# Where VectorE scales and normalises the second four tiles of a fused two-layer kernel: in an attention slot, or between its copies of the opening

## What was changed

VectorE no longer scales and normalises quad 1 in half slot 4. It scales quad 1 after its second copy of keys in the opening, and normalises it between its two copies of odd value tiles. Each of the two now waits, for quad 1, until TensorE has turned the rows of quad 0 out of the same buffer. TensorE turns the scaled rows of quad 1 ahead of the normalised ones, still in half slot 5. No operation is added or left out.

```diff
-        QUAD = {"k0": 1, "relu0": 2, "er0": 3, "xn1": 4, "turn1": 5, "turned1": 6, ...
+        QUAD = {"k0": 1, "relu0": 2, "er0": 3, "turn1": 5, "turned1": 6, ...
...
                 if k == QUAD["turn1"]:
+                    turn_t(1)
                     turn_x(1)
-                    turn_t(1)
...
+            def scale_rows(i):
+                if i:
+                    v.wait_ge(S("tn_turned"), i)
+                for t in range(4 * i, 4 * i + 4):
+                    ins = v.tensor_scalar(tn[:, t % 4, :], X[:, t, :], mean[:, t:t + 1], rrms[:, t:t + 1], ALU.subtract, ALU.mult)
+                ins.then_inc(S("tn_ready"), 1)
...
             def normalise(i):
...
+                if i:
+                    v.wait_ge(S("xn_turned"), i)
+                for t in range(4 * i, 4 * i + 4):
+                    ins = v.tensor_scalar(xn[:, t % 4, :], X[:, t, :], mean[:, t:t + 1], rstd[:, t:t + 1], ALU.subtract, ALU.mult)
                 ins.then_inc(S("xn_ready"), 1)
...
-                if k == QUAD["xn1"]:
-                    normalise(1)
...
             quad_roots(0)
+            scale_rows(0)
             normalise(0)
...
             place_k(0, 0)
             quad_roots(1)
             place_k(0, 1)
+            scale_rows(1)
             odd_values(0)
+            normalise(1)
             odd_values(1)
             place_k(0, 2)
             place_k(0, 3)
```

More of the change, by code:

```diff
@@ L412, in kk_bank @@
             return 4 + h if s else 6
-        QUAD = {"k0": 1, "relu0": 2, "er0": 3, "xn1": 4, "turn1": 5, "turned1": 6, "v2_0": 9, "fo0": 9, "eg1": 10, "values1": 7,
+        QUAD = {"k0": 1, "relu0": 2, "er0": 3, "turn1": 5, "turned1": 6, "v2_0": 9, "fo0": 9, "eg1": 10, "values1": 7,
                 "values1b": 14, "mixed1": 13, "sign": 14, "alpha": 14, "G1": 13, "ramp": 16, "k1": 19, "relu1": 20, "er1": 21,
@@ L1754, in quad_roots @@
                 refine_root(roots[:, :, rows], squares[:, :, rows], root_logs[:, :, rows], i + 1)
-            def normalise(i):
[L1758 to L1766, removed]
+            def scale_rows(i):
[4 more added lines that the diff above has]
+                ins.then_inc(S("tn_ready"), 1)
+            def normalise(i):
+                if i:
+                    v.wait_ge(S("xn_turned"), i)
+                for t in range(4 * i, 4 * i + 4):
+                    ins = v.tensor_scalar(xn[:, t % 4, :], X[:, t, :], mean[:, t:t + 1], rstd[:, t:t + 1], ALU.subtract, ALU.mult)
                 ins.then_inc(S("xn_ready"), 1)
```

## The computation

```python
x = L0_attn_tokens                                  # (4, 1024, 128)
xn = _layernorm(x, axis=-1)                         # "normalised rows", eps 1e-5
# attention of layer 0, on xn:
t = xn * rsqrt(mean(xn * xn, -1) + eps) * rms_w     # "scaled rows"
gates = sigmoid(t @ w_gates)
q, k, v = t @ wq, t @ wk, t @ wv                    # 8 heads of 64, causal softmax
attention = (softmax(q @ k.T * scale) @ v * gates) @ wo
# feed-forward of layer 0, on the same xn:
xr, xk = mu * xn + (1 - mu) * (xn shifted by one row)
ffn = sigmoid(xr @ W_r) * (relu(xk @ W_k) ** 2 @ W_v)
x = x + attention + ffn
# layer 1: gated delta-rule attention and a GELU feed-forward with binarised weights
```

## Where the time went without the edit

| | |
|---|---|
| time, median of 3 runs | 299.51 us (299.34 to 299.74) |
| profiled execution | 299.55 us, span of its slowest core 297.5 us |
| spans of cores 0 to 7 | 297.5, 295.8, 296.7, 297.3, 294.3, 297.3, 295.0, 297.1 us |
| mean granted TensorE clock of cores 0 to 7 | 0.954, 0.965, 0.954, 0.954, 0.969, 0.955, 0.969, 0.954 |
| TensorE matmuls busy | 254.3 us, 85% |
| VectorE busy | 188.1 us, 63% |
| ScalarE busy | 141.3 us, 47% |
| GpSimd busy | 65.0 us, 22% |
| chain that ended last | PE 70%, DVE 14%, ACT 9%, issue 4%, DMA 1% |

### One profiled run, no edit

The page is one execution under the profiler, slowest core; times in us unless marked ns, Lnnn a source line. Parts: engine busy times, 40 slices in busy tenths (PEclk is TensorE's granted clock), DMA queues, the critical chain, the costliest instruction groups (busy, mean ns, idle before and its releaser), DMA issues.

```text
span 297.5 us, 6590 instructions; the slowest of 8 cores (294.3 to 297.5 us)
## 1 busy us (share of the span) xinstructions
PE 254.3 (85%) x2597; PEld 178.6 (60%) x2597; DVE 188.1 (63%) x460; ACT 141.3 (47%) x325; POOL 65.0 (22%) x69
## 2 busy tenths in 40 slices
PE   0798688899888899899899999997997888998764
PEld 0345436465455566576567767665966454998653
DVE  3635556864762665697855669977458685574444
ACT  2142543646445456657444555555534086744311
POOL 1120130001595000556203000040014100440600
PEclk9999869999999999999999999999799799999955
DMA  5696000000000000000000000000000000000001
GB/s 122 162 136 175 2 0 1 2 0 2 0 0 2 0 4 0 2 0 2 0 2 3 2 1 3 0 2 2 0 0 2 4 1 0 2 0 4 3 2 35
DMA packets 9694, 5.10 MB, mean 17 GB/s; under 512 B 5184, under 2 KB 9152, under 8 KB 9664
## 3 DMA queue, kind: packets, MB, share of 16 engines
q1 hardware_dynamic: 9664, 4.68, 7.2%
HBM read 4.42 MB, written 0.26 MB: 16 GB/s over the span
## 4 chain that ended last, share of the span: by engine, by line
PE 70%; DVE 14%; ACT 9%; issue 4%; DMA 1%; POOL 0%; ACTq 0%; DVEq 0%
PE ps_all L1616 11%; PE ps_all L1636 11%; PE ps_all L1599 8%; PE ps_all L1361 7%; PE ps_all L1195 5%; PE ps_all L1248 3%; ACT PT L1037 3%; PE ps_all L1146 3%; PE ps_all L1437 3%; ACT Pbuf L1046 2%; PE ps_all L1623 2%; PE ps_all L1667 2%; PE ps_all L1651 1%; PE ps_all L1350 1%; PE ps_all L1274 1%
## 5 line engine op out<-in xcount | busy, mean ns | idle before, releaser
L2237 DVE TENSOR_REDUCE nb<-ps_all 128x1 f32<-128x128 f32 (+7 forms) x64 | 45.4, 751 | 24.6 <-PE ps_all L1623 24.4
L1037 ACT ACTIVATE PT<-ps_all 128x384 f32<-128x384 f32 (+3 forms) x48 | 21.9, 489 | 57.2 <-PE ps_all L1599 57.2
L1636 PE MATMUL ps_all<-PT,V 128*64 128x128 f32 x576 | 38.8, 278 | 11.3 <-ACT PT L1037 11.0
L1046 ACT ACTIVATE Pbuf<-ps_all,nb 128x128 f32<-128x128 f32 (+7 forms) x64 | 46.9, 743 | 1.7 <-DVE nb L2237 1.6
L1599 PE MATMUL ps_all<-ident,Pbuf 128*128 128x128 f32 x288 | 44.2, 280 | 1.7 <-ACT Pbuf L1046 0.9
L1636 PEld LDWEIGHTS ps_all<-PT,V 128*64 128x64 f32 x576 | 31.5, 137 | 18.5 <-issue 17.6
L2120 DVE COPY PT<-ps_all 128x384 f32<-128x384 f32 (+3 forms) x48 | 25.2, 552 | 25.4 <-PE ps_all L1599 25.1
L1616 PE MATMUL ps_all<-K,Qp 64*128 64x512 f32 (+3 forms) x192 | 40.2, 523 | 0.1
L1599 PEld LDWEIGHTS ps_all<-ident,Pbuf 128*128 128x128 f32 x288 | 31.3, 141 | 7.8 <-issue 5.0
L1616 PEld LDWEIGHTS ps_all<-K,Qp 64*128 64x128 f32 x192 | 16.1, 188 | 15.4 <-issue 14.1
L1437 PEld LDWEIGHTS ps_all<-St,Qp 128*128 128x128 f32 x62 | 10.6, 205 | 8.5 <-DVE St L2067 5.5
(11 more groups left out here) (254 smaller groups left out, 449.5 us busy)
## 6 DMA issues: line engine op xcount, KB each, us to landing
taps<-taps_dram SPq DMA_DIRECT2D x1, 768.0 KB, 5.3
X<-in_L_attn_tokens_dram SPq DMA_DIRECT2D x2, 256.0 KB, 4.5
hT<-in_L_ffn_w_dram SPq DMA_DIRECT2D x2, 256.0 KB, 4.9
Tt<-unit_dram SPq DMA_DIRECT2D x2, 256.0 KB, 6.8
wq_sb<-in_L_attn_wq_dram SPq DMA_DIRECT2D x1, 256.0 KB, 4.3
wk_sb<-in_L_attn_wk_dram SPq DMA_DIRECT2D x1, 256.0 KB, 5.8
kqT<-in_L_attn_wv_dram SPq DMA_DIRECT2D x1, 256.0 KB, 4.0
wo_sb<-in_L_attn_wo_dram SPq DMA_DIRECT2D x1, 256.0 KB, 5.9
```

The costliest lines, as they stand in the source:

```text
L1037: act.activation(turned_weights(p, 1)[:, first * P:last * P], turn_bank(part)[:, 0:(last - first) * P], ACT.Copy).then_inc(S("PTb_copied"), 1)
L1046: act.activation(weights_of(p, hh)[:, 0:W], heads_banks(p, hh)[:, 0:W], ACT.Exp, bias=nb[:, u:u + 1], accum_out=rs[:, u:u + 1]).then_inc(S ...
L1636: ins = pe.matmul(bank(5)[64 * hh:64 * hh + 64, pair * P:(pair + 1) * P], V[:, j, (2 * pair + hh) * E:(2 * pair + hh + 1) * E], turned_wei ...
L2237: v.tensor_reduce(nb[:, u:u + 1], heads_banks(p, hh)[:, 0:W], AX.X, ALU.max, negate=True).then_inc(S("max_ready"), 1)
```

## On the chip

Change in run time: -1.2%.

The changed kernel takes 295.90 us (median of 4 runs, 295.80 to 296.57) against 299.56 us before (4 runs, 299.34 to 299.74): a ratio of 0.9877, 95% interval 0.9863 to 0.9891, or 3.7 us less. In a few executions behind the experiments' numbers four cores ran at a lower clock, and those took 310 to 327 us; the ratios leave them out.

What follows compares the result with a forecast made beforehand. TensorE was taken to bound the kernel where the change acts. 299.5 - 1.5 (wait) - 2.3 (clock) = 295.7 us; the forecast was put a little above, at 296.1 us, with 8 chances in 10 for 294.6 to 298.2 us.

Steps and rivals of the forecast that it cites:

- The wait: Half slot 5: TensorE idles 1.46 us until VectorE has normalised quad 1; with rows ready since the opening, 1.5 us go.
- The fall: From the turning to the same slot's scores: clock drop after the idle time costs 2.3 us, in full on five cores.
- the fall's 2.3 us as a gain of the whole chip: Turning to scores: without the hole the clock stays up on most or all cores, so 2.3 us is subtracted in full.
- the two gains: At the turning and up to the scores: 1.5 us of wait and 2.3 us of clock, both subtracted from 299.5 us.
- Later falls: Behind the stretch: later clock falls can move by the shift in either direction, by about a microsecond.
- stay out: Turning to scores: the clock fall stays out on most or all cores; if it stays on even one, 298.0 us.
- The opening: VectorE's idle times of 1.72 and 1.02 us before the value copies take the moved passes; nothing should be paid.
- the 0.1 us allowed: Opening, VectorE's second copy of values: it may slip by about 0.1 us, with slack before the next keys.

## Looking back

### Why the prediction was right, and where it missed

**The time and its main cause.** The forecast was 296.1 us and 295.9 us came. The cause is TensorE's wait for VectorE at the turning of the second quad's rows. Before, TensorE stood 1.46 us there, and on five of eight cores its granted clock then fell, mostly to the 1.2 GHz level, until 42 us. After, rows are ready and the turning follows at once. From the first transpose of attention to the scores behind the value products the slowest core takes 11.45 us instead of 15.44 us, 3.99 us less; its remainder is the same (255.2 and 255.1 us), and its attention began 0.3 us later, so the span is 3.6 us shorter.

**The wait was sized 0.2 us too small.** The forecast took the idle time of the row, 1.5 us. With the wait but no fall, the stretch takes 13.13 us (the kernel before with the hole filled by six dummy matmuls); with neither, 11.45 us: 1.68 us. Queued transposes also start before the one ahead of them ends (0.17 us from start to start, for a transpose of 0.33 us), which the idle time leaves out.

**The fall was sized right on a core, and its cause was right.** 2.3 us was forecast from two cores of one trace, and 15.44 - 13.13 = 2.31 us is what a filled hole saves on a core. With the hole open the clock fell in this stretch on seven of eight cores, wholly or in part; filled by matmuls or by transposes, it stayed at 1.00 on 16 of 16. The Trainium skill, TensorE: Matmul & The Clock Gate, in its part on the clock gate, has it that idle time lowers the clock and activity releases it; the traces agree, with a hole of 1.46 us against the same hole filled, though one core met the hole and kept its clock.

**The step that missed: the fall's 2.3 us as a gain of the whole chip.** The forecast subtracted it in full. But the one core that had not fallen was itself late: before, it ended at 295.8 us, 1.7 us ahead of the slowest (297.5 us), since its attention had begun 0.5 us later and it met the same two later falls. So in this execution the chip could get back 1.7 us from the fall, not 2.3 us. Taking 1.68 us of wait off that core gives 294.1 us, and the slowest core after the change ended at 293.9 us. The sum still came out near: the fall was 0.6 us too large, the wait 0.2 us too small, and later falls and starts brought another 0.2 us. That the slowest core's remainder was the same in both kernels is luck.

**Whether the two gains add up isn't settled by the dummies.** With the hole filled and the rows no earlier, the kernel took 298.97 us (matmuls) and 298.99 us (transposes), 0.6 to 0.8 us less by the ratios and not 1.7 or 2.3 us. The changed kernel with 1.64 us of dummy transposes put in took 3.4 us more. That looks as if the fall's price reached the end only together with the earlier arrival. But kernels with dummy operations on TensorE have an idle time near 272 us that the others don't have. From one copy of ScalarE to a later one around it they take 14.1 to 14.8 us with twelve dummies and 14.5 to 16.5 us with fifteen, against 13.8 us without. In the profiled execution with the hole filled by matmuls this is 1.0 us on the slowest core, and its attention began 0.6 us later than on the core of before that hadn't fallen: together the whole 1.6 us by which it ended behind that core (297.4 and 295.8 us).

**Later falls were a wide but fair allowance.** The forecast gave them about a microsecond in either direction. Behind the scores, 253.6 to 255.5 us came over the cores after the change, 253.9 to 255.2 us before, for the same instructions, and the slowest of eight cores sets the time. On the slowest cores the two nearly cancelled.

**The fall did not simply stay out.** It did in the stretch, on all cores. But two cores met one earlier, between 26 and 31 us, and took 13.04 us instead of 11.45 us. They ended at 293.8 and 293.4 us, only just ahead of the slowest, and only because their attention had begun about a microsecond earlier. Why it came to them isn't settled. In the four kernels that have this fall it is on the cores whose attention began first (25.8 to 26.5 us); in other kernels cores that began at 25.9 and 26.4 us went without it.

**The opening was free, as forecast.** The passes took 1.83 and 1.18 us in holes of 1.72 and 1.02 us, plus the overlap of instructions; the first copy of values starts 1.92 us after the first product as before, and the second didn't even slip by the 0.1 us allowed.

**What each part is worth.** With the new order of turning undone the kernel took 296.13 us, no difference. With normalising left in the slot and only scaling moved it took 296.44 us, and its trace shows TensorE losing 0.2 us. Moving the scaling, with scaled rows turned first, brings nearly everything.

### What to carry to other kernels

When TensorE stands in one slot for rows that another engine could have made in an idle stretch long before, moving the making is worth the wait plus the fall of the clock that the wait brings on. Compare a core that fell with one that didn't: the stretch gives the price on a core, and the difference of their ends what the chip can get back. Check that the earlier holes really hold the work on the engine it moves to, GpSimd beside it included. And when dummy operations are put in to test a wait, compare stretches far behind them too: they can cost time where nothing was changed.

### What the runs showed that I had not expected

- Dummy operations of TensorE near 34 us made it idle near 272 us, by 0.39 to 1.76 us, longer with more of them, where the profile shows nothing that it waited for. On two cores a fall of the clock followed.
- Up to about 200 us all 64 core traces take the same time behind the scores within 0.07 us; all the scatter of the cores comes later, by falls of the granted clock and, with dummies, by that idle.
- A pass of VectorE over 128x128 that began beside GpSimd's 128x512 product took 1.06 us instead of 0.34 us and ended 0.08 us behind the product, on core 3. The Trainium skill, GPSIMD Engine Reference, Specifications, lists SBUF interfaces shared with VectorE; the rows agree, and GpSimd's own product took 1.18 us there against 1.04 us before.
- Twelve transposes kept the granted clock at 1.00 as well as six matmuls of the same 1.5 us.
